# A decoder layer's cross attention: the mask moves from a TensorE matmul to a minimum on VectorE, and the subtraction of the row maxima to GpSimd

## The chip, the cores and the metric

The kernel runs on one core of a Trainium2 chip. The metric is the time of one execution in microseconds of the device (us). Three runs of the kernel before took 840.37, 841.91 and 843.73 us; the median is 841.91 us.

The engines are called by the names of the profile: PE is TensorE (matmuls and transposes, results in PSUM; PEld is its weight load), DVE is VectorE, ACT is ScalarE, POOL is GpSimd, and SP issues transfers. Each runs its own list of instructions in order, and they meet only at semaphores.

## The reference

The input x has 2 sequences of 1024 tokens of width 256. Three layers follow one another, each with a residual and a layer norm:

```
x = layernorm(x + self_attention(x))                  # 16 heads of 16
x = layernorm(x + cross_attention(x, context, mask))  # 16 heads of 16, 77 context rows
x = layernorm(x + mixture_of_experts(x))              # 8 experts, the best 2 of each token
```

The change lies in the second. For each token and head it computes

```
energy = (Q @ K.T) / 4
energy = where(mask == 0, -1e9, energy)
attn   = softmax(energy, axis=-1)        # over the 77 context rows
out    = attn @ V
```

and the result goes through another matmul (Wo, bo) before the residual. The mask is given for each token and context row; it is 0 for the padding at the end of the context.

## The kernel before

Tokens are cut into NT = 16 tiles of 128 (one token to a partition), and tiles into TG = 4 groups of 4. With tile n, g = n // 4 and i = n % 4.

**Self attention** runs from the start to about 485 us as 16 units. PE makes scores and value products, DVE takes row maxima (L961), ACT takes exponentials (L1486). In the last unit the scores of the first three cross tiles are mixed in on PE (`scores2(0)` to `scores2(2)`), and ACT takes `exp2(0)` and `exp2(1)` between its own exponentials, at fixed places of its list.

**Cross attention** runs from about 465 to 600 us. One tile has 16 heads x 77 = 1232 scores per token, in four PSUM banks (the tensor `quad`), of which there is one set. For each tile:

1. PE, `scores2(n)`: four matmuls (L610) write the mask term `shade` (0 or -2^100) into the four banks, and 16 matmuls in fp32 (L613; 8 for each half of the heads) add the scores onto it. It waits until the tile before has left the banks (`s2_taken`).
2. DVE, `take(n)`: the maximum of each head over PSUM (L1064), then scores minus maximum from PSUM into `sc2` in SBUF, a ring of SR = 4 tiles (L1068). The second of these raises `s2_taken`.
3. ACT, `exp2(n)`: the exponential, in place (L1490).
4. DVE, `sum_probs(n)`: the sum of each head (L1076) and its reciprocal (L1078).
5. POOL, `divide(n)`: the product with the reciprocal, in place (L1780). For the last two tiles DVE does it (`last_divide`, L1087).
6. PE, `turn_probs(n)`: transposes (L631), which ACT copies out (L1504); per group then the value products (L650) and the projection (L659).

The loops of all engines go over n and take up tile n + FAR (FAR = 3) where they finish tile n. The order inside a step is written out by hand. On DVE, step n is: at i = 1 `norm_x2(g-1)` (the norm of the finished group, 4 instructions, L1105), `sum_probs(n+1)`, `sum_probs(n+2)`; at i = 3 (and at i = 0 of groups 1 and 2) `sum_probs(n+1)`; at i = 0 `residual2(g-1)` (adds the projection from PSUM, L1096, and takes statistics, L1099) and `start_moments` (7 small instructions on `lnv`); at n = 3 and n = 7 `norm_x1` (the norm of the next self attention group, 4 instructions, L1056); at n = 6 and 10 `top_two` (the routing of a finished group: small instructions L1112 to L1128); at n = 11 `place(0)` (the rows that the first sequence's tokens take in the experts' list); and always, last, `take(n+3)`. In groups 1 and 2 `take` at i = 0 is given `root_moments` (three small instructions that wait for POOL's square root) to run between.

On POOL, step n is: `divide` of the tiles just summed; at n = 11 and 12 two `scatter`s each (transfers of the routed rows, L1772); at i = 0 a `root` (L1760); at i = 1 and 2 two `add_bias2` each (L1765); at n = 6 and 10 `low_x2(g-1)`, which takes the low half of the normed rows for group g-1, 4 instructions (L1786). The same function stands on DVE (L1170) for groups 2 and 3, in the stage of the experts. After step 12 POOL issues the remaining scatters of the first sequence.

**The experts** run from about 613 us to the end, in 46 blocks of 128 tokens.

POOL builds `shade` from the integer mask near 88 us (L1703), a long time before the first use.

## Time and profile before

| | |
|---|---|
| median of three runs | 841.91 us |
| the profiled execution: its own time | 841.91 us |
| its span | 840.1 us |
| granted PE clock, mean | 0.938 of full |
| DVE busy | 622.3 us (74%) |
| POOL busy | 271.8 us (32%) |

The profile holds one execution. A row gives the line of the kernel, the engine, the operation, what is written and read with its shape, and either start and duration (timeline) or a total and a mean (groups). "x4" on a timeline row means that four instructions on end were merged. An arrow in brackets gives idle time ahead of the instruction and what ended it.

### The profile page before, as it was taken

Reading aid. Unit: us, or ns where it says so; the run is one execution under the profiler, and the core shown is the slowest. Engines: PE = TensorE matmul, PEld = TensorE weight load, DVE = VectorE, ACT = ScalarE, POOL = GpSimd, SP = SyncE. Lnnn points to the kernel's source line nnn. Section 1 sums busy time; section 2 is a strip of 40 time slices with the busy share of each in tenths; the row PEclk is TensorE's granted clock in tenths of the full one; section 3 lists DMA queues with packets and bytes.
Section 4 is the critical chain, followed back from the end, with each engine's and each line's share of the span. In section 5 each row is a group of like instructions: output and inputs, shape, how many; then the busy total and the mean of one; then the engine's idle time right before and its main releaser. Section 6 shows DMA issues by size and latency. Waiting matters only on the chain.

```text
span 840.1 us, 14957 instructions
## 1 busy us (share of the span) xinstructions
PE 711.0 (85%) x4794; PEld 332.3 (40%) x4824; DVE 622.3 (74%) x1078; ACT 487.1 (58%) x982; POOL 271.8 (32%) x241
## 2 busy tenths in 40 slices
PE   6689999999999989999998879888688888778800
PEld 3442222322222222222222245465377566567600
DVE  3497888877888788787876559999547455589755
ACT  2116677777777667777777744543436466457621
POOL 8000400000000189794002143545602654434411
PEclk9898999999999999999999998998779999899965
DMA  7756131040310589897000082000232333413121
GB/s 197 182 123 125 42 72 43 10 86 20 77 38 14 107 241 264 269 256 209 1 1 1 1 291 110 2 2 26 77 108 62 108 96 87 143 53 91 59 100 50
DMA packets 51171, 80.75 MB, mean 96 GB/s; under 512 B 16468, under 2 KB 35415, under 8 KB 49689
## 3 DMA queue, kind: packets, MB, share of 16 engines
q1 hardware_dynamic: 37065, 44.91, 19.9%
q0 software_dynamic: 9952, 31.29, 12.2%
q10 hardware_dynamic: 4080, 3.61, 1.7%
q8 instruction: 42, 0.69, 0.4%
q14 instruction: 32, 0.26, 0.1%
HBM read 48.21 MB, written 33.11 MB: 97 GB/s over the span
## 4 chain that ended last, share of the span: by engine, by line
PE 56%; DVE 23%; DMA 6%; issue 6%; ACT 5%; SPq 2%; POOL 1%; another core or an unknown queue 1%; DVEq 1%; ACTq 0%; POOLq 0%
PE bank L544 12%; PE bank L536 12%; PE quad L517 11%; PE quad L870 6%; DVE rowmax L961 5%; PE bank L887 4%; DMA kstack<-k_parts 3%; PE bank L468 2%; DVE sc L1068 2%; DVE hl L1184 2%; DVE max L1064 2%; ACT probs L1486 2%; DVE sum L1076 1%; DMA qstack<-q_parts 1%
## 5 line engine op out<-in xcount | busy, mean ns | idle before, releaser
L961 DVE TENSOR_REDUCE rowmax<-quad 128x1 f32<-128x1024 f32 x256 | 303.0, 1219 | 75.8 <-PE quad L517 75.1
L1486 ACT ACTIVATE probs<-bank 128x512 f32<-128x512 f32 x512 | 284.0, 595 | 113.6 <-PE bank L536 110.9
L536 PE MATMUL bank<-qstack,kstack 98*128 98x512 bf16 x512 | 193.4, 386 | 11.2 <-ACT probs L1486 9.5
L517 PE MATMUL quad<-kstack,qstack 96*128 96x512 bf16 x512 | 177.8, 387 | 15.7 <-DVE rowmax L961 6.7
L870 PE MATMUL quad<-xbT,w 128*128 128x128 bf16 x1104 | 121.7, 224 | 29.1 <-DVE hl L1184 16.8
L544 PE MATMUL bank<-probs,v_all 128*32 128x512 f32 x1024 | 138.2, 608 | 0.0
L536 PEld LDWEIGHTS bank<-qstack,kstack 98*128 98x128 bf16 x512 | 48.8, 97 | 190.2 <-ACT probs L1486 163.4
L870 PEld LDWEIGHTS quad<-xbT,w 128*128 x1104 | 91.2, 100 | 58.5 <-issue 43.3
L1607 ACT ACTIVATE hid<-quad,b 128x128 f32<-128x128 f32 x184 | 52.5, 369 | 65.6 <-PE quad L870 41.7
L517 PEld LDWEIGHTS quad<-kstack,qstack 96*128 96x128 bf16 x512 | 48.5, 99 | 77.1 <-DVE rowmax L961 39.3
L1824 POOL DMA_INDIRECT y_tokens<-ysb,dest x46 | 49.0, 1066 | 82.3 <-DVE ysb L1198 75.6
L1724 POOL DMA_DIRECT2D w1raw<-in_w x8 | 6.5, 807 | 192.5 <-PE bank L468 192.5
L887 PE MATMUL bank<-w,hh 128*128 x154 | 60.4, 394 | 1.8 <-DVE hl L1184 1.4
L1184 DVE TENSOR_TENSOR hl<-hid,hh 128x512 bf16<-128x512 f32 x46 | 42.7, 929 | 25.4 <-ACT hh L1613 22.0
L1760 POOL TENSOR_TENSOR lnv<-lnv,power 128x4 f32<-128x4 f32 (+1 forms) x14 | 19.1, 1365 | 119.9 <-DVE lnv L1016 119.9
L1780 POOL TENSOR_TENSOR sc<-sc,inv 128x1232 f32<-128x1232 f32 x14 | 31.4, 2249 | 65.0 <-DVE inv L1078 65.0
L887 PE MATMUL bank<-w,hl 128*128 x184 | 51.4, 280 | 0.0
L1504 ACT ACTIVATE pT<-bank 128x512 f32<-128x512 f32 (+1 forms) x48 | 23.8, 525 | 41.4 <-PE bank L631 40.5
L1195 DVE TENSOR_TENSOR ysb<-bank,b 128x256 f32<-128x256 f32 x46 | 19.4, 422 | 26.8 <-PE bank L887 15.6
L1772 POOL DMA_INDIRECT x_sorted<-attn_all,rowof x32 | 32.3, 1010 | 18.2 <-issue 5.7
L544 PEld LDWEIGHTS bank<-probs,v_all 128*32 128x32 f32 x1024 | 20.5, 108 | 37.8 <-issue 26.6
L1064 DVE TENSOR_REDUCE max<-quad 128x16 f32<-128x1232 f32 x16 | 22.8, 1425 | 15.0 <-PE quad L613 14.9
(184 smaller groups left out, 928.3 us busy)
## 6 DMA issues: line engine op xcount, KB each, us to landing
xb<-x_sorted SPq DMA_DIRECT2D x46, 129.0 KB
x_sorted<-blank POOLq DMA_DIRECT2D x6, 774.0 KB, 9.0
w1raw<-in_w POOLq DMA_DIRECT2D x8, 512.0 KB, 6.2
w2raw<-in_w POOLq DMA_DIRECT2D x8, 512.0 KB, 6.5
w_split<-w1two POOLq DMA_DIRECT2D x8, 512.0 KB, 5.7
w_split<-w2two POOLq DMA_DIRECT2D x8, 512.0 KB, 4.1
w<-w_split SPq DMA_DIRECT2D x16, 256.0 KB, 5.6
w<-w_split SPq DMA_DIRECT2D x4, 1024.0 KB, 11.7
```

The source lines that it names most:

```text
L517: mm = pe.matmul(bank[2 * (p % 2) + e], q, kstack[slot][0:MAXROW, j, e * 512:e * 512 + 512], start=True, stop=True)
L536: mm = pe.matmul(bank[4 + i % 2], kstack[slot][0:KROWS, j, kt * P:kt * P + P], qstack[slot][0:KROWS, half, j, :], start=True, stop=True)
L544: pe.matmul(bank[6][32 * j:32 * j + VW, :], v_all[:, u // 2, kt, j, :], probs[:, i % PR, :], start=(kt == 0), stop=(kt == KT - 1), skip_gr ...
L870: mm = pe.matmul(bank[m % 3][:, fc * P:(fc + 1) * P], w1[half][c][fc][:, bass.ds(at, P)], xbT[:, m % 3, 2 * part + c, :], start=(k == 0), ...
L887: mm = pe.matmul(bank[Y_BANK[m % 2]][:, 0:n], a[:, m % 2, fc, :], w2[fc][:, bass.ds(at * (2 * D // P), n)], start=(step == 0), stop=(fc == ...
L961: dve.tensor_reduce(rowmax[:, k % 2, p:p + 1], quad[:, 2 * (p % 2):2 * (p % 2) + 2, :].rearrange("p a n -> p (a n)"), AX_X, ALU.max).then_ ...
L1064: dve.tensor_reduce(most, raw, AX_X, ALU.max).then_inc(s2_max, 1)
L1184: dve.tensor_tensor(hl[:, m % 2, :, :], hid[:, m % 2, :, :], hh[:, m % 2, :, :], ALU.subtract).then_inc(hl_done, 1)
L1486: act.activation(probs[:, i % PR, :], bank[4 + i % 2], ACT.Exp, scale=INV4).then_inc(probs_ready, 1)
L1607: act.activation(hid[:, m % 2, fc, :], bank[m % 3][:, fc * P:(fc + 1) * P], ACT.Relu, bias=b1[:, bass.ds(e, 1), fc]).then_inc(hid_done, 1)
L1772: pool.indirect_dma_start(xs[h], bass.IndirectOffsetOnAxis(ap=rowof[:, j, n:n + 1], axis=0), xsend[:, n, :], None).then_inc(scattered[h], 16)
L1824: pool.indirect_dma_start(ys[h], bass.IndirectOffsetOnAxis(ap=dest[:, m % XB:m % XB + 1], axis=0), ysb[:, m % YB, :], None, bounds_check=2 ...
```

## The change

The mask no longer enters through PE. POOL builds `cap` in fp32 in place of the mask: about 3e38 where a context row is valid, -4e9 where it is masked, in two instructions in place of one. The four matmuls of each tile's mask term are gone.

`take(n)` on DVE first writes min(scores, cap) from PSUM to `sc2`, and that instruction raises `s2_taken`. Then it takes the maximum of each head from `sc2` in SBUF. With a `between`, that now runs between these two.

The subtraction of the maximum is a new function `shift(n)`. POOL does it in place for tiles 0 to 14, as the last of its work for tile n + 3 in step n but ahead of `add_bias2`; DVE does it for tile 15 (`last_shift`), behind `take(15)`. `exp2(n)` waits for it.

`low_x2(0)` and `low_x2(1)` move from POOL to DVE, to the end of steps 6 and 10.

```diff
--- before.py
+++ after.py
@@ -29,7 +29,8 @@
 PR = 8
 EPS = 1e-5
 INV4 = 0.25
-MASKED = -2.0 ** 100
+MASKED = -4.0e9
+NO_CAP = 3.0e38
 SR = 4
 FAR = 3
 HALF = H // 2
@@ -57,7 +58,7 @@
 Q_BLOCKS = ((0, 0, 3), (48, 0, 2), (80, 0, 1))
 K_BLOCKS = ((0, 0, 3), (48, 1, 2), (80, 2, 1))
 EC = 17
-MASK_STEPS = 8
+MASK_STEPS = 9
 SOON = 14
 LATE = 6
 LOADS = len(Q_BLOCKS) + len(K_BLOCKS)
@@ -146,7 +147,6 @@
         xbeta = [v[:, 0:HT * D].rearrange("p (n d) -> p n d", d=D) for v in xbeta]
         cap = sb("cap", [P, NT, SC])
         maski = cap[:, :, :].bitcast(I32)
-        shade = sb("shade", [P, NT, SC], BF16)
         power = sb("power", [P, NT])
         rows = {n: sb(f"{n}_row", [P, D]) for n in ("cbv", "cbo", "gamma", "beta")}
         cbq, cbk = sb("cbq", [P, 2]), sb("cbk", [P, 2])
@@ -238,11 +238,11 @@
         mask_step = sem("mask_step")
         cross_ready, k2_done, v2_done = sem("cross_ready"), sem("k2_done"), sem("v2_done")
         chain, root_wanted, root_done = map(sem, ("chain", "root_wanted", "root_done"))
-        last_divided = sem("last_divided")
+        last_shifted, last_divided = sem("last_shifted"), sem("last_divided")
         x1_done, x1_turned, x1T_done, x1b_done = map(sem, ("x1_done", "x1_turned", "x1T_done", "x1b_done"))
         v2_placed, v2_zeroed = sem("v2_placed"), sem("v2_zeroed")
         q2_ready, q2_done = sem("q2_ready"), sem("q2_done")
-        s2_ready, s2_taken, s2_max, p2_exp = map(sem, ("s2_ready", "s2_taken", "s2_max", "p2_exp"))
+        s2_ready, s2_taken, s2_max, s2_shifted, p2_exp = map(sem, ("s2_ready", "s2_taken", "s2_max", "s2_shifted", "p2_exp"))
         s2_summed, s2_recip, p2_done, p2_turned, pT_done = map(sem, ("s2_summed", "s2_recip", "p2_done", "p2_turned", "pT_done"))
         o2_ready, o2T_done = sem("o2_ready"), sem("o2T_done")
         y2_ready, y2_done = sem("y2_ready"), sem("y2_done")
@@ -606,13 +606,11 @@
                         pe.wait_ge(s2_taken, n)
                     if n == NT - 2:
                         pe.wait_ge(ranks_taken, 1)
-                    for e in range(4):
-                        pe.matmul(bank[e][:, 0:4 * SC], ident16[:, :], shade[:, n:n + 1, :].to_broadcast([P, 4, SC]), start=True, stop=False, skip_group_check=True)
                 for e in range(4):
                     rows_ = slice(2 * HD * e, 2 * HD * e + 2 * HD)
                     mm = pe.matmul(bank[e][:, 2 * SC * half:2 * SC * half + 2 * SC], q2T[rows_, half, i * P:i * P + P],
                                    kbd[rows_, g // 2, half, 2 * e:2 * e + 2, :].rearrange("p h s -> p (h s)"),
-                                   start=False, stop=True, skip_group_check=True)
+                                   start=True, stop=True, skip_group_check=True)
                 if half == 1:
                     mm.then_inc(s2_ready, 1)
 
@@ -1058,17 +1056,17 @@
 
             def take(n, between=None):
 
-                raw = quad[:, :, 0:4 * SC].rearrange("p e (h s) -> p e h s", s=SC)
-                most = max2[:, n % SR, :].rearrange("p (e h) -> p e h", e=4)
                 dve.wait_ge(s2_ready, n + 1)
-                dve.tensor_reduce(most, raw, AX_X, ALU.max).then_inc(s2_max, 1)
-                dve.wait_ge(s2_max, n + 1)
                 if n >= SR:
                     dve.wait_ge(p2_turned, 3 * (n - SR) + 3)
-                dve.tensor_tensor(sc2[:, n % SR, :, :].rearrange("p (e h) s -> p e h s", e=4), raw,
-                                  most.rearrange("p e (h o) -> p e h o", o=1).to_broadcast([P, 4, 4, SC]), ALU.subtract).then_inc(s2_taken, 1)
+                dve.tensor_tensor(sc2[:, n % SR, :, :].rearrange("p (e h) s -> p e h s", e=4),
+                                  quad[:, :, 0:4 * SC].rearrange("p e (h s) -> p e h s", s=SC),
+                                  cap[:, n:n + 1, :].rearrange("p o (u s) -> p o u s", u=1).to_broadcast([P, 4, 4, SC]),
+                                  ALU.min).then_inc(s2_taken, 1)
                 if between is not None:
                     between()
+                dve.wait_ge(s2_taken, n + 1)
+                dve.tensor_reduce(max2[:, n % SR, :], sc2[:, n % SR, :, :], AX_X, ALU.max).then_inc(s2_max, 1)
 
             def sum_probs(n):
 
@@ -1079,6 +1077,13 @@
 
             def over_heads(v):
                 return v.rearrange("p (h o) -> p h o", o=1).to_broadcast([P, H, SC])
+
+            def last_shift():
+
+                n = NT - 1
+                dve.wait_ge(s2_max, n + 1)
+                sc = sc2[:, n % SR, :, :]
+                dve.tensor_tensor(sc, sc, over_heads(max2[:, n % SR, :]), ALU.subtract).then_inc(last_shifted, 1)
 
             def last_divide(n):
 
@@ -1308,10 +1313,14 @@
                     take(n + FAR, lambda: root_moments(4 * g - 4, 4 * g))
                 elif n + FAR < NT:
                     take(n + FAR)
+                if n + FAR == NT - 1:
+                    last_shift()
                 if n == 2:
                     bn = add_attention((KT + 6, KT + 7))
                     link(bn)
                     start_moments(KT, NT)
+                if i == 2 and 0 < g < TG - 1:
+                    low_x2(g - 1)
             root_moments(NT - 8, NT - 4)
             norm_x2(TG - 2)
             top_two(TG - 2)
@@ -1486,7 +1495,10 @@
                 act.activation(probs[:, i % PR, :], bank[4 + i % 2], ACT.Exp, scale=INV4).then_inc(probs_ready, 1)
 
             def exp2(n):
-                act.wait_ge(s2_taken, n + 1)
+                if n < NT - 1:
+                    act.wait_ge(s2_shifted, n + 1)
+                else:
+                    act.wait_ge(last_shifted, 1)
                 act.activation(sc2[:, n % SR, :, :], sc2[:, n % SR, :, :], ACT.Exp, scale=INV4).then_inc(p2_exp, 1)
 
             def keep_turned(n):
@@ -1700,7 +1712,8 @@
             pool.memset(credit[:, 5:6], 0.0).then_inc(v2_zeroed, 1)
             pool.wait_ge(loaded["late_loaded"], 16 * LATE)
             pool.tensor_copy(before16[:, :], before[:, :]).then_inc(constants_done, 1)
-            step(pool.tensor_scalar(shade[:, :, :], maski[:, :, :], 0.0, MASKED, ALU.is_equal, ALU.mult))
+            step(pool.tensor_scalar(cap[:, :, :], maski[:, :, :], 0.0, -NO_CAP, ALU.is_equal, ALU.mult))
+            step(pool.tensor_scalar(cap[:, :, :], cap[:, :, :], NO_CAP, MASKED, ALU.add, ALU.add))
             pool.wait_ge(k2_done, 1)
             for b in range(B):
                 for half in range(2):
@@ -1774,21 +1787,23 @@
             def over_heads(v):
                 return v.rearrange("p (h o) -> p h o", o=1).to_broadcast([P, H, SC])
 
+            def shift(n):
+                pool.wait_ge(s2_max, n + 1)
+                sc = sc2[:, n % SR, :, :]
+                pool.tensor_tensor(sc, sc, over_heads(max2[:, n % SR, :]), ALU.subtract).then_inc(s2_shifted, 1)
+
             def divide(n):
                 pool.wait_ge(s2_recip, n + 1)
                 sc = sc2[:, n % SR, :, :]
                 pool.tensor_tensor(sc, sc, over_heads(inv2[:, n % SR, :]), ALU.mult).then_inc(p2_done, 1)
 
-            def low_x2(g):
-
-                for n in range(4 * g, 4 * g + 4):
-                    pool.wait_ge(xrow_done, n + 1)
-                    pool.tensor_tensor(xrow[:, n, D:2 * D], xres[:, n, :], xrow[:, n, 0:D], ALU.subtract).then_inc(xlow_done, 1)
-
             root(1, 0, KT)
             for n in range(4):
                 add_bias2(n)
+            shift(0)
+            shift(1)
             divide(0)
+            shift(2)
             divide(1)
             for n in range(NT - 3):
                 g, i = n // 4, n % 4
@@ -1806,13 +1821,13 @@
                         scatter(1, j)
                 if i == 0 and g:
                     root(2 + g, 4 * g - 4, 4 * g)
+                if n + FAR < NT - 1:
+                    shift(n + FAR)
                 if i in (1, 2) and g < TG - 1:
                     add_bias2(4 * g + 2 + 2 * i)
                     add_bias2(4 * g + 3 + 2 * i)
                 if n == 2:
                     root(2, KT, NT)
-                if i == 2 and 0 < g < TG - 1:
-                    low_x2(g - 1)
             for k in range(2, HT):
                 for j in range(2):
                     scatter(k, j)

```

## Rows read from the trace of the kernel before

**Rows 1.** Part 1 of the page: busy time, share of the span, instructions
```profile
PE 711.0 (85%) x4794; PEld 332.3 (40%) x4824; DVE 622.3 (74%) x1078; ACT 487.1 (58%) x982; POOL 271.8 (32%) x241
```

**Rows 2.** Busy time by stretch: PE, PEld, DVE, ACT, POOL, then PE clock, DMA share, GB/s
```profile
515.00:555.00 40.00, 35.04 (x268) 23.52 (x267) 38.81 (x81) 18.78 (x34) 17.91 (x15) 0.96 0.00 1
555.00:599.00 44.00, 36.23 (x269) 22.80 (x268) 41.74 (x86) 20.75 (x35) 26.96 (x24) 0.84 0.08 28
```

**Rows 3.** Who waited for whom, 455 to 615: total us, times, longest
```profile
DVE max L1064 <- PE quad L613: 14.9, 5, 6.9
```

**Rows 4.** Groups of DVE instructions, 486 to 599: count, busy, mean ns, idle before
```profile
L1076 DVE TENSOR_REDUCE sum<-sc 128x16 f32<-128x1232 f32 x14 | 19.9, 1423 | 3.0 <-ACT sc L1490 3.0
L1068 DVE TENSOR_TENSOR sc<-quad,max 128x1232 f32<-128x1232 f32 x13 | 18.7, 1441 | 0.4
L1064 DVE TENSOR_REDUCE max<-quad 128x16 f32<-128x1232 f32 x13 | 18.5, 1421 | 4.2 <-PE quad L613 4.2
```

**Rows 5.** Groups of POOL instructions, 455 to 599
```profile
L1780 POOL TENSOR_TENSOR sc<-sc,inv 128x1232 f32<-128x1232 f32 x14 | 31.4, 2249 | 65.0 <-DVE inv L1078 65.0
L1765 POOL TENSOR_TENSOR xres<-x,cbo_row 128x256 f32<-128x256 f32 x16 | 11.3, 738 | 2.1 <-DVE x L1056 2.1
```

**Rows 6.** Instructions on the tile shade: ns min/median/max, first and last start
```profile
L610 PE MATMUL quad<-shade,ident x64: 293/298/466, 465.0 to 586.0; 128*128 128x308 bf16 x64
L1703 POOL TENSOR_SCALAR shade<-cap x1: 4393/4393/4393, 88.3 to 88.3; 128x1232 bf16<-128x1232 int32 x1
```

**Rows 7.** Timeline, DVE then POOL, 543 to 554: start, duration, operation
```profile
543.33 3.23 DVE L1056 TENSOR_SCALAR x<-xres,lnv 128x256 f32<-128x256 f32 x4
550.93 0.69 DVE L1096 TENSOR_TENSOR xres<-bank,xres 128x256 f32<-128x256 f32 x2
...
553.63 0.17 DVE L1008 TENSOR_TENSOR lnv<-stats 128x4 f32<-128x4 f32 x1
...
543.49 2.27 POOL L1780 TENSOR_TENSOR sc<-sc,inv 128x1232 f32<-128x1232 f32 x1 [4.55 <-DVE inv L1078]
551.09 2.25 POOL L1780 TENSOR_TENSOR sc<-sc,inv 128x1232 f32<-128x1232 f32 x1 [5.33 <-DVE inv L1078]
```

**Rows 8.** Timeline, DVE and POOL, 526 to 539: a norm, then group 0's routing
```profile
526.15 1.38 DVE L1105 TENSOR_SCALAR xres<-xres,lnv 128x256 f32<-128x256 f32 x4
535.81 1.28 DVE L1123 TENSOR_TENSOR pick<-iota,topf 128x32 f32<-128x32 f32 x2
538.88 1.43 DVE L1064 TENSOR_REDUCE max<-quad 128x16 f32<-128x1232 f32 x1
...
529.24 4.45 POOL L1780 TENSOR_TENSOR sc<-sc,inv 128x1232 f32<-128x1232 f32 x2 [5.33 <-DVE inv L1078]
```

**Rows 9.** Timeline, DVE, after 614, where POOL does no arithmetic
```profile
614.44 0.29 DVE L1123 TENSOR_TENSOR pick<-iota,topf 128x32 f32<-128x32 f32 x2
630.58 1.42 DVE L1170 TENSOR_TENSOR attn_all<-xres,attn_all 128x256 bf16<-128x256 f32 x4
```

**Rows 10.** Timeline, 560 to 566: DVE's sum and subtraction beside two POOL divisions
```profile
560.74 1.42 DVE L1076 TENSOR_REDUCE sum<-sc 128x16 f32<-128x1232 f32 x1
563.78 1.44 DVE L1068 TENSOR_TENSOR sc<-quad,max 128x1232 f32<-128x1232 f32 x1
...
560.91 4.46 POOL L1780 TENSOR_TENSOR sc<-sc,inv 128x1232 f32<-128x1232 f32 x2 [5.33 <-DVE inv L1078]
```

**Rows 11.** Timeline, the first tiles: DVE, then ACT, then PE
```profile
466.60 1.44 DVE L1064 TENSOR_REDUCE max<-quad 128x16 f32<-128x1232 f32 x1 [6.87 <-PE quad L613]
503.92 1.44 DVE L1064 TENSOR_REDUCE max<-quad 128x16 f32<-128x1232 f32 x1 [3.58 <-PE quad L613]
...
469.72 1.22 ACT L1490 ACTIVATE sc<-sc 128x1232 f32<-128x1232 f32 x1
...
500.39 1.21 PE L610 MATMUL quad<-shade,ident 128*128 128x308 bf16 x4 [3.44 <-DVE sc L1068]
```

**Rows 12.** The chain that ended last, at the end of the stage
```profile
590.21 1.44 DVE sc L1068
```

## The prediction

> **What bounds the kernel now.** I read the page's busy shares first: over the whole span PE leads with 85%, DVE has 74%, POOL 32% [rows 1]. That average does not decide here, since the change acts only between 465 and 600 us. So I took the busy time by stretch next: from 515 to 555 DVE works 38.81 of 40.00 us and from 555 to 599 41.74 of 44.00, while PE has 35.04 and 36.23 and POOL 17.91 and 26.96 [rows 2]. The waits say the same. DVE waited for PE's scores 14.9 us in five pieces [rows 3], 6.87 of them before the first tile and 3.58 before tile 5 [rows 11]. From 486 on, with 13 tiles to go, that is 4.2 us in all, and 3.0 for one exponential [rows 4]; both lie ahead of 504. POOL idles 65.0 us for DVE's reciprocals [rows 5]. So from tile 6 on DVE's own list is the path: a microsecond added to it moves the end, and one taken from PE moves nothing.
>
> **What DVE's list loses and gains in plain work.** A tile's maximum costs 1421 ns from PSUM, a sum over the same 1232 elements costs 1423 ns from SBUF, and the subtraction from PSUM 1441 ns [rows 4]. The minimum reads PSUM and one SBUF operand as the subtraction did, and the new maximum has the sum's form. So 16 tiles cost what they did. The Trainium skill has another price (Perfetto Trace Analysis, Optimizing Scalar/DVE Operations): about 60 ns of access overhead for DVE on SBUF and 125 on PSUM; by that, an estimate, 16 maxima would save 1.0 us. The rows 1421 and 1423 show no such gap, and I count none.
>
> Added to DVE are `last_shift`, 1.44 us like the subtraction, and two `low_x2`, each 1.42 us when nothing disturbs it [rows 9].
>
> **What POOL's new work does to DVE.** 15 shifts have the shape of the divisions, 2249 ns each: 33.7 us more on POOL, half as much as its 65.0 of idle time [rows 5]. POOL has room. The question is what DVE does meanwhile. Four norms take 1.38 us with POOL idle [rows 8] and 3.23 us when a division starts 0.16 us after them [rows 7]: the first gets through, the others wait until the division is over. Price: 1.85 us. In routing, the two `pick` instructions cost 1.28 us beside POOL's short ones [rows 8] and 0.29 beside none [rows 9]; DVE gets about one instruction in for each of POOL's. Untouched are reductions and instructions with a PSUM operand: sum and subtraction run in 1.42 and 1.44 us under two divisions [rows 10], residual additions at 0.69 for two under another [rows 7]. So sums, minimum and maximum are safe; norms, `low_x2` and the small steps on SBUF are not. A shift starts when the maximum of its tile ends, which is just when DVE takes up its next instruction.
>
> The Trainium skill speaks against such a move: GpSimd and DVE share a read port, so handing work from one to the other might not help (Perfetto Trace Analysis, Optimizing Scalar/DVE Operations). By that sentence the move gives nothing; the rows above price it as a loss.
>
> Step by step, for groups 1 and 2 (tiles 4 to 11):
> - i = 0: counted from the end of the maximum, `shift` and the division behind it end at 0.08 + 2 x 2.25 = 4.58 us; sum (1.63 with its reciprocal) and residual (550.93 to 553.63, 2.70 [rows 7]) let DVE's moments begin at 4.33: +0.25.
> - i = 0 to 1: the shift starts as `norm_x2` does. The form is that of [rows 7]: +1.85. It also covers ACT's exponential (2.33 + 1.2 = 3.5 us after the maximum; DVE needs it after 3.2 + 1.6 = 4.8), so no wait for ACT is added.
> - i = 2, `top_two`: today its six small steps on SBUF run against eight short POOL instructions, and it ends 538.88 - 529.24 = 9.64 us after the start of that step's first division [rows 8]. Then: two divisions and a shift to 6.7, which hold the first small step, two additions that hold two more to 8.1, three free ones: 8.8 us. -0.85.
> - i = 2, `low_x2` on DVE, right behind a maximum: one instruction gets in, the shift holds the next until 2.41, and two `add_bias2` of about 0.7 each [rows 5] hold one more each. 4.1 us: +4.1.
> - i = 3: `norm_x1` and `place(0)` already run against divisions and still do: 0.
>
> Per group 5.35 us, for two 10.7.
>
> **The tiles before.** Here PE matters. The first minimum starts 0.7 us earlier, as four mask matmuls go (64 of 298 ns in all, 19 us that are otherwise off the path) [rows 6, 11]. But the first exponential, now at 469.72 [rows 11], waits for the shift: minimum from 465.9, maximum, shift from 468.9 to 471.2. ACT stands about 1.5 us in the middle of its own exponentials, on which PE waits, so the last unit ends some 0.35 us later, not 2 earlier (+1.0, -0.65 for one more mask that goes). Two sets of attention additions then meet a division or shift (+1.5 for tiles 4, 5 of the second half; for the next two +3.5, as POOL has two shifts and four `add_bias2` queued). Against this stands tile 5: its scores waited 3.44 us for `s2_taken`, until 500.39, and its maximum started at 503.92 [rows 11]; the release comes one instruction earlier and the scores need no mask, so it starts near 501. By tile 6 I find -0.3 us. Ends: -5.3, if neither ACT's stall nor the additions cost anything, and +2, if the release buys nothing.
>
> **The end.** After the last tile's subtraction comes the chain to the last sum with no gap [rows 12]. Minimum and maximum take its place, then `last_shift`: +1.44. Shift 14 delays the remaining scatters by 2.25 us, but the routed rows are first wanted at the end of a chain that itself grew 1.44. The last value products, transposes and routing of the third group stand in it and cover the other 0.81: 0; without that cover 0.8. The mask's second instruction on POOL, at most 4.39 us like the first, lies near 93 us, 370 us ahead of the first use [rows 6, 11], beside reductions, which nothing on POOL holds: 0. At worst one short step of DVE meets it: 4.
>
> **Sum** against the profiled execution, whose own time, 841.91, is also the median: 841.91 - 0.3 + 10.7 + 1.44 = 853.8 us. Bounds of the terms: `low_x2` between 1.42 (free) and 5 us each, the norm between 0 and 2.25, routing from -1.7 to 0 for both, the beginning -5.3 to +2.
>
> **Rivals.**
> 1. PE's relief wins (faster). Place: the five waits of DVE for scores. Of 14.9 us the 6.9 of the first shrink by 0.7 only; were the other 8.0 to go whole, that is -8.7, against +1.44, +2.84 for a free `low_x2` and -1.7 in routing: -6.1, 835.8 us. It decides if shifts never meet DVE's SBUF work and ACT's stall is absorbed. For: 3.58 us of waiting are plainly the release's. Against: [rows 7].
> 2. No change: POOL's shifts collide little. The beginning brings -3, `low_x2` and `last_shift` +4.3, routing -1.7, one norm in two is hit, +1.9: 843.4.
> 3. The new step in the softmax chain is exposed. Maximum to exponential grows by 2.33 us, and if ACT, in order behind transposed copies, comes late at every sum, DVE waits about 1 us more per tile on 10 tiles: 864 us. For: DVE waited 3.0 us for an exponential already without the step [rows 4]. Against: only one of 14 sums did, and the norm's delay gives the tightest one time.
>
> **Chances.** Forecast 0.67; rival 1 0.08; rival 2 0.13; rival 3 0.12. Half a per cent, 4.2 us, is about what a measurement of this kernel can tell from no change: faster means under 837.7, slower over 846.1. Of the forecast's own spread a little lies under 846; hence 0.07, 0.13, 0.80. The range 845 to 860 comes from the terms' bounds and takes in the edge of rival 2.
>
> **What would show it.** Right: the subtraction group gone from DVE and 15 POOL instructions of about 2.25 us in its place; `norm_x2` of groups 0 and 1 near 3.2 us for four; DVE's `low_x2` in the cross stage near 4 us for four, but 1.42 for groups 2 and 3; busy share of DVE still over 90% from 515 on; ACT idle 1 to 2 us ahead of the first cross exponential; the scores of tile 5 started before 500. Wrong: POOL's shifts stretched while DVE's norms stay at 1.38, which would mean that POOL gives way and shift, not DVE, is late; or DVE idle ahead of sums, which is rival 3; or the stage's end near 598.

## The result and the profile after

The changed kernel takes 853.62 us, the median of 4 runs (852.44 to 858.36); the kernel before, run beside it, takes 841.38 (840.37 to 843.73, also 4). The ratio is 1.0158, with a 95% interval of 1.0132 to 1.0185: the change makes the kernel 1.6% slower. The forecast was 853.8. The profiled execution of the changed kernel took 856.25 us, its span is 854.4, which is 14.3 more than the 840.1 of before.

Part 1 of the page after, to be held against [rows 1]:

```profile
PE 713.2 (83%) x4760; PEld 332.1 (39%) x4760; DVE 639.0 (75%) x1087; ACT 487.8 (57%) x982; POOL 305.5 (36%) x249
```

POOL has 33.7 us more: the 15 shifts (34.4) and the mask's second instruction (4.4) came, the two `low_x2` (2.56 each on POOL) went. DVE has 16.7 us more. Its planned additions were 1.44 (`last_shift`) and 2.84 (two free `low_x2`), 4.3 in all; the other 12.4 us are not new work, they are instructions of the same shape that take longer. PE has 34 matmul records fewer, not the 64 that left the code, as the trace misses some.

To say where the 14.3 us went I cut the span at four instructions of DVE that both kernels have: the first `norm_x1`, the first instruction of tile 6, that of tile 14, and `norm_x2(2)` at the end of the stage. First the timeline of before (start, duration, operation):

```profile
453.01 1.38 DVE L1056 TENSOR_SCALAR x<-xres,lnv 128x256 f32<-128x256 f32 x4
...
485.54 0.26 DVE L1220 RECIPROCAL rden<-bank 128x16 f32<-128x16 f32 x1 [1.73 <-PE bank L727]
...
497.48 1.38 DVE L1064 TENSOR_REDUCE max<-quad 128x16 f32<-128x1232 f32 x1
...
514.81 1.43 DVE L1064 TENSOR_REDUCE max<-quad 128x16 f32<-128x1232 f32 x1
...
582.26 1.44 DVE L1064 TENSOR_REDUCE max<-quad 128x16 f32<-128x1232 f32 x1
...
598.37 1.38 DVE L1105 TENSOR_SCALAR xres<-xres,lnv 128x256 f32<-128x256 f32 x4
```

The same cuts in the changed kernel, with the instructions between them that the prediction priced:

```profile
454.70 1.38 DVE L1054 TENSOR_SCALAR x<-xres,lnv 128x256 f32<-128x256 f32 x4
...
489.75 0.26 DVE L1225 RECIPROCAL rden<-bank 128x16 f32<-128x16 f32 x1 [0.51 <-PE bank L725]
...
501.14 1.38 DVE L1062 TENSOR_TENSOR sc<-quad,cap 128x1232 f32<-128x1232 f32 x1
...
504.02 1.44 DVE L1062 TENSOR_TENSOR sc<-quad,cap 128x1232 f32<-128x1232 f32 x1
...
517.75 1.43 DVE L1062 TENSOR_TENSOR sc<-quad,cap 128x1232 f32<-128x1232 f32 x1
...
529.11 3.31 DVE L1110 TENSOR_SCALAR xres<-xres,lnv 128x256 f32<-128x256 f32 x4
...
545.89 4.55 DVE L1175 TENSOR_TENSOR attn_all<-xres,attn_all 128x256 bf16<-128x256 f32 x4
...
596.43 1.43 DVE L1062 TENSOR_TENSOR sc<-quad,cap 128x1232 f32<-128x1232 f32 x1
...
605.85 1.44 DVE L1086 TENSOR_TENSOR sc<-sc,max 128x1232 f32<-128x1232 f32 x1
...
614.01 1.39 DVE L1110 TENSOR_SCALAR xres<-xres,lnv 128x256 f32<-128x256 f32 x4
```

| stretch | before, us | after, us | difference | predicted |
|---|---|---|---|---|
| start to the first `norm_x1` | 453.0 | 454.7 | +1.7 | 0 |
| A: to tile 6 | 61.8 | 63.1 | +1.3 | -0.3 |
| B: tile 6 to tile 14 | 67.5 | 78.7 | +11.2 | +10.7 |
| C: tile 14 to `norm_x2(2)` | 16.1 | 17.6 | +1.5 | +1.44 |
| D: the rest | 241.7 | 240.4 | -1.3 | 0 |

The first line is not the change: over the thirteen profiled kernels, which up to there differ in the mask's instructions near 90 us at most, this point lies between 451.5 and 456.6. Executions of one kernel lie 2 to 9 us apart, so that a median of four tells 1% but hardly 0.3%. The stretches are cut inside one execution and do not carry what came before. B repeats well where the code in it is the same (78.68 and 78.06 in `after` and `exp_late`, 74.26 and 74.28 in `low_pool` and `combo`, all below), and differences of 2 us are read from it. A does not: four executions of the changed kernel's code for A gave 61.4 to 63.1, and the part on the prediction says why.

What DVE does between tiles is the limit, as it was before (38.81 of 40 us in [rows 2]). The busy time by stretch (columns as in [rows 2]):

```profile
515.00:555.00 40.00, 33.47 (x229) 23.11 (x222) 37.46 (x72) 16.80 (x29) 23.21 (x14) 0.87 0.00 0
555.00:613.00 58.00, 39.85 (x284) 26.36 (x281) 55.09 (x106) 22.72 (x39) 37.93 (x26) 0.79 0.06 20
```

DVE is busy 94 and 95% of the two stretches, with fewer instructions in the first 40 us (72 against 81): some take longer. PE's busy time fell, 35.04 to 33.47, and so did its granted clock, a mean of 0.96 of the full 2.4 GHz to 0.87. That PE idles more for DVE and its clock follows is my reading; no run here tests it. A slower PE can cost something too: in B DVE waits 3.3 us for PE, where it waited 1.3.

### The profile page after: what moved, and what is told of

Its sections match the earlier page's. It is cut to its first block, busy times and chain, and to the rows that moved or that the text cites. A ratio compares the mean times of both kernels' runs of the same rounds, so it can differ in the third digit from the quotient of the medians.

```text
span 854.4 us, 14878 instructions
## 1 busy us (share of the span) xinstructions
PE 713.2 (83%) x4760; PEld 332.1 (39%) x4760; DVE 639.0 (75%) x1087; ACT 487.8 (57%) x982; POOL 305.5 (36%) x249
## 4 chain that ended last, share of the span: by engine, by line
PE 54%; DVE 26%; DMA 6%; issue 5%; ACT 4%; POOL 2%; SPq 1%; DVEq 1%; another core or an unknown queue 1%; ACTq 0%; POOLq 0%
PE bank L544 12%; PE bank L536 12%; PE quad L517 11%; DVE rowmax L959 6%; PE quad L868 6%; PE bank L885 5%; DMA kstack<-k_parts 3%; PE bank L468 2%; DVE hl L1189 2%; DVE sc L1062 2%; ACT probs L1495 2%; DVE sum L1074 2%; DVE max L1069 2%; DMA qstack<-q_parts 1%; DVE attn_all L1175 1%
## 5 line engine op out<-in xcount | busy, mean ns | idle before, releaser
L536 PE MATMUL bank<-qstack,kstack 98*128 98x512 bf16 x512 | 195.0, 389 | 12.9 <-ACT probs L1495 11.2
L544 PE MATMUL bank<-probs,v_all 128*32 128x512 f32 x1024 | 140.3, 617 | 0.0
L885 PE MATMUL bank<-w,hh 128*128 x184 | 71.8, 392 | 1.7 <-DVE hl L1189 1.7
L1793 POOL TENSOR_TENSOR sc<-sc,max 128x1232 f32<-128x1232 f32 x15 | 34.4, 2296 | 45.0 <-DVE max L1069 45.0
L629 PE MATMUL bank<-ident,sc 128*128 128x128 f32 (+1 forms) x160 | 30.7, 337 | 15.7 <-POOL sc L1798 6.6
L1798 POOL TENSOR_TENSOR sc<-sc,inv 128x1232 f32<-128x1232 f32 x14 | 31.4, 2251 | 12.6 <-DVE inv L1076 12.6
```

Source lines behind the costliest of these rows:

```text
L536: mm = pe.matmul(bank[4 + i % 2], kstack[slot][0:KROWS, j, kt * P:kt * P + P], qstack[slot][0:KROWS, half, j, :], start=True, stop=True)
L544: pe.matmul(bank[6][32 * j:32 * j + VW, :], v_all[:, u // 2, kt, j, :], probs[:, i % PR, :], start=(kt == 0), stop=(kt == KT - 1), skip_gr ...
L885: mm = pe.matmul(bank[Y_BANK[m % 2]][:, 0:n], a[:, m % 2, fc, :], w2[fc][:, bass.ds(at * (2 * D // P), n)], start=(step == 0), stop=(fc == ...
L1793: pool.tensor_tensor(sc, sc, over_heads(max2[:, n % SR, :]), ALU.subtract).then_inc(s2_shifted, 1)
```

## Where the time went, by group and by wait

Groups of DVE's instructions from 486 to 613, against [rows 4]:

```profile
L1074 DVE TENSOR_REDUCE sum<-sc 128x16 f32<-128x1232 f32 x15 | 21.2, 1416 | 2.2 <-ACT sc L1502 2.2
L1069 DVE TENSOR_REDUCE max<-sc 128x16 f32<-128x1232 f32 x13 | 18.7, 1436 | 0.4
L1062 DVE TENSOR_TENSOR sc<-quad,cap 128x1232 f32<-128x1232 f32 x13 | 18.5, 1422 | 0.6 <-PE quad L611 0.6
L1175 DVE TENSOR_TENSOR attn_all<-xres,attn_all 128x256 bf16<-128x256 f32 x8 | 9.1, 1196 | 0.0
```

The three wide instructions per tile cost what they did, 1416 to 1436 ns. The idle time ahead of the scores fell from 4.2 us to 0.6. This is the earlier release of the banks together with PE's relief; it is real, but it is 3.6 us, where DVE's small instructions take 12 us longer in all. The last line is `low_x2`: eight take 9.1 us, where 2.84 is the free price (1.42 for four in [rows 9]).

POOL's two wide groups from 455 to 613:

```profile
L1793 POOL TENSOR_TENSOR sc<-sc,max 128x1232 f32<-128x1232 f32 x15 | 34.4, 2296 | 45.0 <-DVE max L1069 45.0
L1798 POOL TENSOR_TENSOR sc<-sc,inv 128x1232 f32<-128x1232 f32 x14 | 31.4, 2251 | 12.6 <-DVE inv L1076 12.6
```

POOL's idle time for DVE is 57.6 us (45.0 + 12.6) where it was 65.0. POOL was never short of time. What changed is when it works: its timeline beside the two DVE rows at 529.11 and 545.89 reads

```profile
529.27 2.35 POOL L1793 TENSOR_TENSOR sc<-sc,max 128x1232 f32<-128x1232 f32 x1 [2.29 <-DVE max L1069]
...
546.05 2.36 POOL L1793 TENSOR_TENSOR sc<-sc,max 128x1232 f32<-128x1232 f32 x1 [3.90 <-DVE max L1069]
548.37 1.78 POOL L1778 TENSOR_TENSOR xres<-x,cbo_row 128x256 f32<-128x256 f32 x2
```

Each shift starts 0.16 us behind the first of four DVE instructions; that one gets through, the next waits until the shift is over, and the last two behind it. The shift itself is hardly stretched: 2.35 us against 2.25. At 546 two `add_bias2` follow, and `low_x2` ends with them.

## The experiments

The theory (P) says: POOL's new wide instructions hold DVE's small SBUF instructions, and DVE's list is the path. The rival (C, the prediction's third) says: what costs is the longer chain from a tile's maximum over the shift and the exponential to its sum. Eleven kernels, in three sets; the kernel before ran beside each set, at 842.39, 841.18 and 841.29 us, and the ratio is to the one beside it. Here are all of them in the four stretches:

| kernel | A | B | C | D | median us | ratio to before, 95% |
|---|---|---|---|---|---|---|
| before | 61.8 | 67.5 | 16.1 | 241.7 | 841.38 | |
| after | 63.1 | 78.7 | 17.6 | 240.4 | 853.62 | 1.0158, 1.0132 to 1.0185 |
| low_ahead | 61.4 | 76.4 | 17.6 | 241.7 | 855.03 | 1.0141, 1.0106 to 1.0176 |
| norm_between | 62.7 | 78.0 | 17.6 | 240.1 | 853.75 | 1.0145, 1.0120 to 1.0171 |
| low_pool | 62.8 | 74.3 | 17.6 | 240.4 | 850.98 | 1.0108, 1.0064 to 1.0152 |
| exp_late | 59.7 | 78.1 | 17.6 | 241.2 | 853.00 | 1.0141, 1.0114 to 1.0167 |
| combo | 59.7 | 74.3 | 17.6 | 240.1 | 848.59 | 1.0105, 1.0050 to 1.0160 |
| shift_dve | 60.8 | 77.3 | 18.9 | 237.3 | 849.65 | 1.0097, 1.0065 to 1.0130 |
| b_dummy | 64.3 | 76.7 | 16.1 | 240.0 | 854.92 | 1.0155, 1.0126 to 1.0185 |
| b_memset | 63.2 | 74.2 | 16.1 | 240.1 | 849.94 | 1.0115, 1.0066 to 1.0165 |
| b_low | 61.8 | 67.6 | 16.0 | 240.8 | 839.24 | 0.9983, 0.9956 to 1.0010 |
| b_norm | 61.0 | 68.8 | 16.0 | 239.0 | 840.87 | 0.9994, 0.9974 to 1.0015 |
| b_nomask | 58.4 | 68.4 | 16.0 | 238.5 | 838.77 | 0.9970, 0.9948 to 0.9992 |

And what DVE did in B, in us. The last three columns are the waits that the profile names; it puts the rest of the idle time down to none.

| kernel | B | DVE busy | idle | for PE | for POOL | for ACT |
|---|---|---|---|---|---|---|
| before | 67.45 | 64.45 | 3.0 | 1.3 | 0 | 0 |
| after | 78.68 | 73.69 | 5.0 | 3.3 | 0 | 0 |
| low_ahead | 76.41 | 68.79 | 7.6 | 1.2 | 2.2 | 2.6 |
| norm_between | 77.96 | 72.30 | 5.7 | 0 | 0 | 4.0 |
| low_pool | 74.26 | 67.59 | 6.7 | 0.8 | 2.2 | 2.0 |
| shift_dve | 77.30 | 75.12 | 2.2 | 0 | 0 | 0.2 |
| b_dummy | 76.71 | 67.56 | 9.2 | 5.3 | 2.2 | 0 |
| b_memset | 74.22 | 67.12 | 7.1 | 3.1 | 2.2 | 0 |

Of the 11.2 us that the change adds to B, 9.2 are longer work of DVE (2.84 of it the plain price of `low_x2`) and 2.0 are waits for PE. None is a wait for an exponential.

### b_dummy: POOL's load without the chain

This is the kernel before, its arithmetic and its chain untouched. POOL gets 15 instructions of the shift's shape on data that nobody wants, at the shift's places.

```diff
+            def busy(n):
+                pool.wait_ge(s2_taken, n + 1)
+                pool.wait_ge(s2_shifted, n)
+                pool.tensor_tensor(cap[:, :, :], cap[:, :, :], over_heads(slots[:, :]), ALU.subtract).then_inc(s2_shifted, 1)
...
+                if n + FAR < NT - 1:
+                    busy(n + FAR)
```

> The kernel before, with 15 more POOL instructions at the places of the shifts: each starts when its tile's subtraction on DVE is over, has the shape of a shift (128x1232, two operands in SBUF) and works on the old mask's tile, which nobody reads any more. No exponential waits for it. Theory P (the port, and POOL's queue behind the instruction, cost most of the change): the norms of groups 0 and 1 take 3.3 us in place of 1.38, norm_x1 of the last group waits for additions queued behind a dummy; 847, 4 to 6 above the kernel before. Theory C (the length of the chain costs): within 1 us of the kernel before.

Measured: 854.92 us, with A +2.5 and B +9.3. Nobody waits for these instructions, `low_x2` is still on POOL, and the exponential follows the subtraction as before: the longer chain C is not needed for a loss of this size. That it is as large as the change's own is luck, and my expectation missed twice: 847 was 8 us too low, and the norms of groups 0 and 1 were not held. DVE's timeline (its long instructions and what it waited for):

```profile
510.33 2.80 DVE L1038 TENSOR_TENSOR xres<-xres,attn_all 128x256 f32<-128x256 f32 x2
...
531.97 2.24 DVE L1024 SCALAR_TENSOR_TENSOR lnv<-lnv 128x4 f32<-128x4 f32 x1
...
534.45 1.38 DVE L1105 TENSOR_SCALAR xres<-xres,lnv 128x256 f32<-128x256 f32 x4
...
554.49 2.71 DVE L1056 TENSOR_SCALAR x<-xres,lnv 128x256 f32<-128x256 f32 x4 [2.19 <-POOL xres L1765]
```

and POOL's at the first two places:

```profile
510.49 2.36 POOL L1780 TENSOR_TENSOR cap<-cap,slots 128x1232 f32<-128x1232 f32 x1 [2.88 <-DVE sc L1068]
...
531.95 2.25 POOL L1780 TENSOR_TENSOR cap<-cap,slots 128x1232 f32<-128x1232 f32 x1 [1.82 <-DVE sc L1068]
```

Two additions that cost 0.75 us before take 2.80; an instruction of 4 elements per row, 0.16 us when free (at 613.61 in the changed kernel), takes 2.24, as long as POOL's beside it (2.25). In this kernel the steps of `root_moments` stand between the dummy's start and the norm, so one of them is held, and the norm behind it runs free, in 1.38. The last row shows something that the prediction did not have: `norm_x1` waits 2.19 us for `add_bias2`. POOL works in order, so the 0.7 us addition that DVE wants stands behind a wide instruction. The price is therefore in parts: DVE's instructions held while POOL works, and POOL's other work that comes late. In B the first is 3.1 us here (DVE busy 67.56 for 64.45) and the waits are 6.2 more, 2.2 for `add_bias2` and 4.0 for PE, which itself waited 4.6 us for POOL's divisions instead of 2.7. In the changed kernel it is the other way round: 9.2 of work, 6.4 of that held, and 2.0 of waits.

### b_memset: which of the parts

The same POOL time, but by instructions that only write (two fills of 1.16 us in place of one of 2.25).

```diff
# against b_dummy
-                pool.wait_ge(s2_shifted, n)
-                pool.tensor_tensor(cap[:, :, :], cap[:, :, :], over_heads(slots[:, :]), ALU.subtract).then_inc(s2_shifted, 1)
+                for k in range(2):
+                    pool.wait_ge(s2_shifted, 2 * n + k)
+                    pool.memset(cap[:, :, :], 0.0).then_inc(s2_shifted, 1)
```

> As b_dummy, the kernel before with 15 extra pieces of POOL work at the places of the shifts, but each piece is two memsets of 128x1232, about 1.1 us each by the rate of the memsets at the start: the same 2.2 us on POOL, which write SBUF and read nothing. If the port's read side is what holds DVE: two-input DVE instructions pass, and what is left is POOL's queue (additions behind the piece) and perhaps the norms; 843 to 846. If POOL's occupied queue alone is the cost: 853, as b_dummy.

Measured: 849.94 us, A +1.4, B +6.8, above the expected time. So instructions that only write cost most of it. DVE, then POOL:

```profile
506.41 0.75 DVE L1038 TENSOR_TENSOR xres<-xres,attn_all 128x256 f32<-128x256 f32 x2
...
527.36 2.67 DVE L1105 TENSOR_SCALAR xres<-xres,lnv 128x256 f32<-128x256 f32 x4
...
547.62 2.71 DVE L1056 TENSOR_SCALAR x<-xres,lnv 128x256 f32<-128x256 f32 x4 [2.22 <-POOL xres L1765]
```

```profile
506.55 2.31 POOL L1781 MEMSET cap<- 128x1232 f32 x2 [2.82 <-DVE sc L1068]
...
526.91 2.33 POOL L1781 MEMSET cap<- 128x1232 f32 x2 [1.80 <-DVE sc L1068]
```

The two additions, which read two SBUF operands, pass at full speed under the fills (0.75 us; 2.80 under the two-input instruction). The four norms, which read one operand and scalars, do not (2.67 against 1.38). And `norm_x1` waits as long for `add_bias2` as before, 2.22 us, whichever kind of instruction stands ahead of it in POOL's queue. The Trainium skill tells these cases apart (SBUF — State Buffer, Who interferes with whom): a DVE instruction with two SBUF inputs contends with a GpSimd instruction that reads, not with one that only writes, and one in a two-port mode, which `tensor_scalar` can enter, contends with GpSimd as well. The rows agree for the first kind, 0.75 and 2.80. For the norms they agree as far as the hold goes, 2.67; whether a norm runs in such a mode is not seen from its time, 0.34 us for 256 elements. My expectation had counted on the fills freeing more than they did, since it gave the queue and the norms only 2 to 5 us together.

### low_pool, low_ahead, b_low: what `low_x2` on DVE costs

`low_pool` gives the function back to POOL at its old place in the changed kernel; `low_ahead` keeps it on DVE, two instructions earlier, ahead of the step's minimum; `b_low` puts it on DVE in the kernel before.

```diff
# low_pool: on DVE
-                if i == 2 and 0 < g < TG - 1:
-                    low_x2(g - 1)
...
# low_pool: on POOL, at the end of its step
+                if i == 2 and 0 < g < TG - 1:
+                    low_x2(g - 1)
```

> The changed kernel with low_x2(0) and low_x2(1) back on POOL at the end of its steps 6 and 10. DVE loses 2 x 4.55 us. Theory P: POOL then holds one shift, two additions and four low_x2 (6.4 us) behind the maximum, so divisions 8, 12 and 13 come late, and moments and place(0) run against them: some 5 of the 9.1 are given back, near 849.5. Theory Q (POOL has room; a function on POOL is free to DVE): 844.5.

Measured: B -4.4 us, the median 850.98. The two instances cost 2 x 4.55 = 9.1 us in place, so their removal gives half of that back. DVE's work falls by 6.1 us, as other small instructions now meet POOL's `low_x2`, and 2.2 for POOL and 2.0 for an exponential come as new waits, against 2.5 less for PE. The first of them:

```profile
550.35 2.71 DVE L1054 TENSOR_SCALAR x<-xres,lnv 128x256 f32<-128x256 f32 x4 [2.19 <-POOL xres L1776]
```

```diff
# low_ahead
                 if n + FAR in SCORED:
                     top_two(SCORED.index(n + FAR))
+                if i == 2 and 0 < g < TG - 1:
+                    low_x2(g - 1)
...
-                if i == 2 and 0 < g < TG - 1:
-                    low_x2(g - 1)
```

> The changed kernel with low_x2(0) and low_x2(1) on DVE placed ahead of take(n+3) in steps 6 and 10, in place of behind it. Same instructions, other place. Theory P (the shared port: a DVE instruction that reads two SBUF operands waits for the POOL instruction in flight, and a shift is in flight just behind each maximum): ahead of take POOL has nothing left, so the four instructions cost 1.42 us in place of 4.55, and the end comes 2 x 3.1 = 6.3 us earlier, near 847.3. Theory C (the longer chain maximum, shift, exponential, sum is what costs): maximum and shift move 1.4 us later each, so 853.6 or up to 2.8 more.

Measured: each `low_x2` back at 1.42 us, 6.3 us less for these, and B shorter by only 2.3; the median, 855.03, shows nothing. DVE's timeline and its waits from 455 to 615 (total, times, longest) tell why:

```profile
534.32 1.44 DVE L1074 TENSOR_REDUCE sum<-sc 128x16 f32<-128x1232 f32 x1 [0.62 <-ACT sc L1502]
542.84 1.42 DVE L1175 TENSOR_TENSOR attn_all<-xres,attn_all 128x256 bf16<-128x256 f32 x4
...
550.89 3.22 DVE L1054 TENSOR_SCALAR x<-xres,lnv 128x256 f32<-128x256 f32 x4 [2.18 <-POOL xres L1778]
...
586.73 1.44 DVE L1074 TENSOR_REDUCE sum<-sc 128x16 f32<-128x1232 f32 x1 [2.00 <-ACT sc L1502]
```

```profile
DVE sum L1074 <- ACT sc L1502: 4.9, 4, 2.0
DVE x L1054 <- POOL xres L1778: 2.2, 1, 2.2
```

The stretched `low_x2` had covered the shift and the exponential of the same tile and POOL's late additions. Once it is short, DVE stands and waits: 0.62 and 2.00 for the exponential, 2.18 for POOL. In B its work falls by 4.9 (other small instructions lose 1.4) and its idle time grows by 2.6, as it waits 2.1 less for PE.

```diff
# b_low, in the kernel before: the same move to DVE, nothing else
+                if i == 2 and 0 < g < TG - 1:
+                    low_x2(g - 1)
...
-                if i == 2 and 0 < g < TG - 1:
-                    low_x2(g - 1)
```

> The kernel before with low_x2(0) and low_x2(1) on DVE at the end of steps 6 and 10: that part of the change alone. No shift is in flight there, so theory P has each at 1.42 us in place of 4.55, and the routing, which loses four POOL instructions running against it, 1 to 2 us shorter: 842, no change. Moving low_x2 as such costing 4.5 each: 850.

Measured: 839.24 us, ratio 0.9983 (0.9956 to 1.0010), B 67.6. Without shifts each of the two is free of delay,

```profile
541.22 1.42 DVE L1170 TENSOR_TENSOR attn_all<-xres,attn_all 128x256 bf16<-128x256 f32 x4
```

and the steps with it are 1.35 us longer. The routing gives that back: POOL has four short instructions fewer beside it, and its two steps are 0.5 and 2.1 us shorter. So the same edit costs 0 in the kernel before and 4.4 us in B beside the shifts: its price is not its own work but what POOL does beside it.

### norm_between: the other held instruction

```diff
-                    if 0 < g < TG - 1:
-                        norm_x2(g - 1)
...
-                    take(n + FAR, lambda: root_moments(4 * g - 4, 4 * g))
+                    take(n + FAR, lambda: (root_moments(4 * g - 4, 4 * g), norm_x2(g - 1)))
```

`norm_x2` runs between minimum and maximum, before the shift can start.

> The changed kernel with norm_x2(0) and norm_x2(1) placed between the minimum and the maximum of take(7) and take(11), in place of behind the maximum, where the shift holds them. Theory P by itself: 3.31 us become 1.38, twice 1.9 less, 849.8. Theory P with the chain: the maximum comes 1.4 us later, and only one sum (1.6 us) is left to cover shift and exponential (3.5 us behind the maximum), so the gain is given back as a wait of DVE for ACT of about 1.9 us before the sums of tiles 7 and 11: 853.6, within 1. Theory C: the same wait, and slower than 854.

Measured: B -0.7 us, the median unchanged. The timeline:

```profile
526.24 1.38 DVE L1110 TENSOR_SCALAR xres<-xres,lnv 128x256 f32<-128x256 f32 x4
...
532.60 1.44 DVE L1074 TENSOR_REDUCE sum<-sc 128x16 f32<-128x1232 f32 x1 [2.00 <-ACT sc L1500]
```

The norm is free again, 1.93 us saved, and 2.00 us come back as DVE's wait for the exponential. Here the chain C does bind, but only once the cover is gone: in the changed kernel a held norm fills the time that the shift needs.

### shift_dve: is POOL the right place at all

All shifts on DVE, none on POOL.

```diff
+                if n < NT - 1:
+                    dve.wait_ge(s2_max, n + 1)
+                    sc = sc2[:, n % SR, :, :]
+                    dve.tensor_tensor(sc, sc, over_heads(max2[:, n % SR, :]), ALU.subtract).then_inc(s2_shifted, 1)
...
-                if n + FAR < NT - 1:
-                    shift(n + FAR)
```

> The changed kernel with all 16 shifts on DVE, each right behind its maximum, and none on POOL. DVE gains 15 x 1.44 = 21.6 us of work. Theory P: the norms go back to 1.38, low_x2 to 1.42, and the wait of the first exponential shrinks; 21.6 - 3.9 - 6.3 - 1 - 3 of it hidden in DVE's early idle time: 861. Without any effect of the port: 873.

Measured: 849.65 us. B is 77.3, 1.4 less than in the changed kernel, although DVE does eight more instructions of 1.47 us in it (11.7 in all); its busy time there is only 1.4 us more than the changed kernel's. DVE's timeline, and its group of shifts:

```profile
526.86 1.38 DVE L1114 TENSOR_SCALAR xres<-xres,lnv 128x256 f32<-128x256 f32 x4
...
543.08 1.43 DVE L1179 TENSOR_TENSOR attn_all<-xres,attn_all 128x256 bf16<-128x256 f32 x4
```

```profile
L1073 DVE TENSOR_TENSOR sc<-sc,max 128x1232 f32<-128x1232 f32 x15 | 22.0, 1468 | 0.5
```

Norm and `low_x2` are free. A shift on POOL took as much of DVE's time as the shift on DVE would. My expected time was 11 us too high: it had all 15 at 1.44, but those of the first tiles lie where DVE idles (A is 2.2 us shorter than after's). D is 3.1 us shorter without an edit in it, so that the stretch B says more here than the median.

### exp_late and combo: the beginning

```diff
-                        elif i == 4 * START2[1] + 5:
+                        elif i == 4 * START2[1] + 8:
                             exp2(0)
```

ACT takes the first cross exponential three of its own exponentials later, after the shift.

> The changed kernel with ACT's exp2(0) three exponentials later in the last self attention unit (behind its exponential 20 in place of 17), so that shift 0 is over when ACT comes to it. Theory P: ACT's wait of 2.06 us goes and the last unit ends 2 to 3 us earlier; the end comes about 2 us earlier, 851.6. Theory R (what follows waits for DVE and POOL in any case): the stage's tile 6 starts where it did, 853.6.

Measured: A 59.7, 3.3 less than after (1.7 to 3.3 less than the four executions of its code) and 2.1 less than before; the median, 853.00, is too coarse for it. What ACT did in the changed kernel:

```profile
473.05 1.23 ACT L1502 ACTIVATE sc<-sc 128x1232 f32<-128x1232 f32 x1 [2.06 <-POOL sc L1793]
```

It stood 2.06 us, and the last unit's normalisation, counted from the first `norm_x1`, came at 35.05 us (489.75 - 454.70) where it was 32.53 (485.54 - 453.01). In `exp_late` it comes at 30.76:

```profile
482.62 0.20 DVE L1225 RECIPROCAL rden<-bank 128x16 f32<-128x16 f32 x1
```

`combo` is `low_pool` and `exp_late` together.

> The changed kernel with low_x2(0), (1) back on POOL (low_pool) and exp2(0) three exponentials later (exp_late) together. By the spans of the stretches in those two runs, 4.4 us from tile 6 to tile 14 and 3.4 us ahead of tile 6, which lie one after the other and should add: 7 to 8 below the changed kernel, 846.5. If one gives the other back: 850.

Measured: A 59.7 and B 74.3, exactly the two parts, and 848.59 us: the best form of the changed kernel that I found, still 1.0105 of before (1.0050 to 1.0160).

### b_nomask: what PE's relief is worth

The kernel before without its mask: the padded context rows take part in the softmax.

```diff
-                    for e in range(4):
-                        pe.matmul(bank[e][:, 0:4 * SC], ident16[:, :], shade[:, n:n + 1, :].to_broadcast([P, 4, SC]), start=True, stop=False, skip_group_check=True)
...
-                                   start=False, stop=True, skip_group_check=True)
+                                   start=True, stop=True, skip_group_check=True)
```

> The kernel before without the 64 mask matmuls on PE, so that masked context rows take part in the softmax. Everything else is as it was. My reading (PE is off the path from tile 6 on): the first tiles come 1 to 2 us earlier, 840.9. Rival 1 of the prediction (PE's relief is worth more): 836 or less.

Measured: 838.77 us, ratio 0.9970 (0.9948 to 0.9992). A is 3.4 us shorter, B 0.9 longer. PE's 64 matmuls, 19 us of its time, are worth about 2.5 us of the end (0.7 to 4.4 by the interval). What the stretches show of it lies ahead of tile 6, where DVE does wait for scores; D is 3.2 us shorter without an edit in it. Rival 1 had 8.7.

### b_norm: a held norm of the kernel before

`norm_x1(3)` moves ahead of a sum, away from the division that holds it in [rows 7].

```diff
                 elif i == 3 and g < TG - 1 or i == 0 and 0 < g < TG - 1:
+                    if i == 3 and g == 1:
+                        norm_x1(3)
                     sum_probs(n + 1)
...
-                if i == 3 and g == 1:
-                    norm_x1(3)
```

> The kernel before with norm_x1(3) in step 7 ahead of sum_probs(8) in place of behind it. Behind it a division starts with it, and it takes 3.23 us; ahead of it POOL is idle. Theory P: 1.38 us for the four, 1.85 less in all, 840.5. If division 8 comes 1.4 us later and PE needs it: no change, 842.4.

Measured: 840.87, ratio 0.9994 (0.9974 to 1.0015). The norm takes 1.37 us in place of 3.23, and tile 10 then waits for its scores:

```profile
541.46 1.37 DVE L1056 TENSOR_SCALAR x<-xres,lnv 128x256 f32<-128x256 f32 x4
...
547.48 1.44 DVE L1064 TENSOR_REDUCE max<-quad 128x16 f32<-128x1232 f32 x1 [3.01 <-PE quad L613]
```

B is 1.3 us longer. The division of tile 8 starts 1.3 us later, counted from tile 9's maximum, behind the later sum; that PE's transposes and the next scores follow it is my reading of the order of PE's list. A held instruction is not always a loss of its own length.

## Why the prediction held, and which terms were off

- **DVE's list is the path from tile 6 on.** B +11.2 us for 10.7 predicted, 9.2 of it DVE's own work and 2.0 waits for PE that the forecast did not have.
- **The norm**, +1.85: measured 3.31 - 1.38 = +1.93. **`low_x2`**, 4.1: measured 4.55, because the two `add_bias2` ran 1.78 us for two where I had 1.4. **Moments**, +0.25: +0.14. **Routing**, -0.85: -0.65 and -0.87 for the two groups, but by another road, and in that by luck: in the first the small steps took 2.1 us less, and DVE waited 1.44 us for their logits (L1117, from PE) where it had waited 0.36, and 0.38 for the scores behind them. The terms' sum is 11.7; counted from tile to tile the norm's step grew 1.75 and that of `low_x2` 4.48, which makes the 11.2 of the stretch.
- **`last_shift`**, +1.44: the row at 605.85 has 1.44, and C grew by 1.5. The scatters' delay cost nothing, as D did not grow.
- **The second mask instruction** took 4.38 us at 92.63 and held nobody. Cost 0, as forecast.
- **The beginning** is the term that was mis-sized: -0.3 predicted, +1.3 measured. ACT stood 2.06 us, for 1.5; but the step that failed is the one behind it, "the last unit ends some 0.35 us later": it ended 2.5 us later. What the forecast had no term for is PE's granted clock. The table below the list shows it.
- **The scores' waits** from 486 on fell from 4.2 us to 0.6; they went ahead of tile 6, as said.
- **What I had wrong about the cause though the number came out**: I took the held time of `low_x2` and the norm as a pure loss. `low_ahead` and `norm_between` show that this time also covered the shift, the exponential and POOL's queue: freed of 6.3 and 3.9 us (two norms at 1.93), B gains 2.3 and 0.7. And a term was missing, short work of POOL queued behind wide work. In the changed kernel the held instructions hide that wait; where `low_x2` is freed or moved back to POOL, it comes out at 2.18 and 2.19 us.
- **Rival 1** (PE's relief wins): `b_nomask` gives about 2.5 us for it, against some 12. **Rival 2** (few collisions): both norms and both `low_x2` collided. **Rival 3** (exposed chain): in the changed kernel DVE waits for exponentials 2.5 us in two pieces, 2.2 of it at 499.50, less than in the one wait of before (3.0), and none in B; `b_dummy` loses as much without the chain. It falls as the cause, and stands as what limits the repair.

The beginning, in the four kernels with the same code in A and in three others to hold against them, one execution each:

| kernel | ACT's idle time before its first cross exponential, us | granted clock, mean of the 32 us from the first `norm_x1` | last unit's normalisation, us after it | A |
|---|---|---|---|---|
| after | 2.06 | 0.89 | 35.05 | 63.1 |
| low_pool | 2.06 | 0.89 | 34.78 | 62.8 |
| norm_between | 2.06 | 0.95 | 33.76 | 62.7 |
| low_ahead | 2.06 | 1.00 | 32.45 | 61.4 |
| exp_late | 0 | 1.00 | 30.76 | 59.7 |
| before | 0 | 1.00 | 32.53 | 61.8 |
| b_nomask | 0 | 1.00 | 30.81 | 58.4 |

At full clock the stall costs 1.7 us (32.45 for 30.76) and PE's relief gives 1.7 (30.81 for 32.53), where the forecast had +1.0 and -0.65; the two cancel, and A is 0.4 shorter than before, near the -0.3. In the profiled execution of the changed kernel PE worked only 2.03 of the 4 us from 470.70, where ACT stands (3.49 at the same place before), and the clock over the next 8 us was 0.59, part of it at the 1.2 GHz level. With it the last unit ends 2.6 us later than in `low_ahead`, behind the same stall. `low_ahead` had the same gap in PE's work (2.01 of 4) and kept its clock, so that the gap does not always bring the fall; no run tells what decides it.

The step that was expected to pay did: tile 4 to tile 5 shrank from 6.44 us (497.48 to 503.92) to 2.88 (501.14 to 504.02). In `low_ahead`, where tile 4 is on time, it is 3.83, and `b_nomask`, PE's relief alone, has 5.29: of those 2.6 us, 1.15 are the relief and the rest the earlier release. In the changed kernel tile 4 itself was late, 46.44 us after the first `norm_x1` for 44.47, so tile 5 came 1.6 us earlier on that count where 2.9 were forecast, and its scores started at 502.57, not before 500. Behind tile 5 the additions cost +2.8 us (10.89 to 13.73), for 3.5 in the forecast. 2.0 - 3.6 + 2.8 is the 1.3 of A, rounded. The forecast shows no sum for its -0.3: 2.9 earlier and 3.5 later would make +0.6.

The waits of DVE in the changed kernel, 455 to 625, against [rows 3]:

```profile
DVE sc L1062 <- PE quad L611: 12.9, 5, 6.3
...
DVE sum L1074 <- ACT sc L1502: 2.5, 2, 2.2
```

`b_dummy` adds 9.3 us to B and `low_pool`, the changed kernel with the same functions on the same engines, 6.8. DVE works the same in both (67.56 and 67.59 us); the 2.5 us between them are waits. `b_dummy` waits 4.5 us more for PE, whose banks come free one DVE instruction later there, and `low_pool` 2.0 more for an exponential.

Open: D is 1.3 us shorter in the changed kernel and up to 4.4 shorter in others without any edit there, and the profile does not show why. ACT has one wait in it for which the profile names no engine; it is 3.8 us before and 4.0 after, and only where it is much shorter, 2.3 in `shift_dve`, can it be a part.

## What to carry to other kernels

Idle time of GpSimd is not free room: before a wide instruction moves there, list what VectorE does in the 2 us after it starts, and price each of its small SBUF instructions as held until GpSimd is done; here a stretch with eight subtractions on GpSimd took 1.4 us longer than with all eight on VectorE. Look as well at what short GpSimd work then stands behind the wide one, and who waits for it. And when a held instruction is freed, ask first which later wait its time had covered: of 6.3 us freed here, 2.3 reached the end of the stretch.
